# Unread matmuls in TensorE's waits between the layers, and averages that start before the last eviction

**Trace summary.** One profiled execution on the slowest core, in us unless ns is written; L12 is line 12 of the kernel. 1 busy time (PEld: TensorE's weight loads), 2 busy tenths in 40 slices (PEclk: granted clock), 3 DMA queues, 4 the chain that ended last, 5 costly groups with the idle time before them and its releaser, 6 DMA issues.

```text
span 3177.6 us, 121345 instructions
## 1 busy us (share of the span) xinstructions
PE 2803.5 (88%) x51470; PEld 1260.5 (40%) x51470; DVE 1487.9 (47%) x2696; ACT 1161.1 (37%) x1147; POOL 684.2 (22%) x2122
## 2 busy tenths in 40 slices
PE   0999979999799996999879998799987999889998
PEld 0254423355235442354324543234432345323443
DVE  5544445544445444554345544454544545345441
ACT  0433333433334233343333333333343333433334
POOL 2222212212122121221212222222121221222211
PEclk9999999999999998999999999999999999999998
DMA  7766498774977658777597785976768667787645
GB/s 269 211 185 185 159 353 209 196 195 161 334 194 205 191 178 329 191 203 206 191 312 187 183 224 207 297 188 178 221 249 265 184 182 200 289 244 187 168 125 214
DMA packets 115288, 687.17 MB, mean 216 GB/s; under 512 B 30976, under 2 KB 31616, under 8 KB 34048
## 3 DMA queue, kind: packets, MB, share of 16 engines
q0 software_dynamic: 56320, 339.54, 35.9%
q1 hardware_dynamic: 58368, 339.40, 35.0%
HBM read 136.95 MB, written 134.49 MB: 85 GB/s over the span
## 4 chain that ended last, share of the span: by engine, by line
PE 79%; DMA 11%; DVE 3%; issue 3%; ACT 2%; POOL 1%; SPq 1%; DVEq 0%; another core or an unknown queue 0%; POOLq 0%; ACTq 0%
PE psum L867 69%; PE psum L896 9%; DMA image<-x 6%; DMA out<-image 4%; DMA image<-image 1%; ACT image L543 1%; DVE stats L652 1%; ACT image L519 1%; PE psum L913 0%; POOL root L372 0%; SPq L278 0%; DVE raw_stats L622 0%; PE psum L979 0%; DVE agg L710 0%; DVE square_w L746 0%
## 5 line engine op out<-in xcount | busy, mean ns | idle before, releaser
L867 PE MATMUL psum<-image,square_w 64*32 64x512 f32 x40960 | 2262.7, 599 | 52.2 <-DVE square_w L746 43.0
L867 PEld LDWEIGHTS psum<-image,square_w 64*32 64x32 f32 x40960 | 1034.0, 107 | 1242.8 <-issue 1172.0
L527 ACT ACTIVATE image<-psum,square_offset 128x1024 f32<-128x1024 f32 x720 | 803.1, 1115 | 1459.6 <-PE psum L867 1290.1
L639 DVE BATCH_NORM_STATS2 stats<-image 128x6 f32<-128x512 f32 x720 | 499.5, 694 | 1035.6 <-ACT image L527 1029.4
L896 PE MATMUL psum<-image,diagonal_w 64*32 64x512 f32 x8192 | 489.7, 615 | 109.2 <-ACT image L543 78.9
L411 POOL DMA_DIRECT2D image<-image x360 | 177.7, 494 | 1524.4 <-PE psum L867 860.3
L640 DVE BATCH_NORM_STATS2 stats<-image 128x6 f32<-128x512 f32 x720 | 487.1, 677 | 0.0
L622 DVE BATCH_NORM_STATS2 raw_stats<-image 128x6 f32<-128x512 f32 x512 | 315.4, 680 | 326.6 <-DMA image<-x 313.3
L543 ACT ACTIVATE image<-psum,offset 128x1024 f32<-128x1024 f32 x232 | 250.7, 1112 | 369.0 <-PE psum L896 178.7
L896 PEld LDWEIGHTS psum<-image,diagonal_w 64*32 64x32 f32 x8192 | 171.4, 109 | 400.0 <-issue 220.3
L413 POOL DMA_DIRECT2D image<-image x360 | 176.4, 490 | 20.4 <-issue 18.2
(11 more groups left out here) (88 smaller groups left out, 582.2 us busy)
## 6 DMA issues: line engine op xcount, KB each, us to landing
image<-image SPq DMA_DIRECT2D x752, 259.0 KB, 5.2
image<-image POOLq DMA_DIRECT2D x744, 259.0 KB, 5.2
image<-x POOLq DMA_DIRECT2D x128, 1036.0 KB, 12.5
out<-image SPq DMA_DIRECT2D x128, 1024.0 KB, 12.2
image<-image SPq DMA_DIRECT2D x16, 194.2 KB, 5.5
image<-image POOLq DMA_DIRECT2D x16, 194.2 KB, 4.2
image<-image POOLq DMA_DIRECT2D x32, 64.8 KB, 4.5
image<-image SPq DMA_DIRECT2D x16, 64.8 KB, 6.0
```

Of the source, the lines that this page charges most:

```text
L527: nc.scalar.activation(image[:, u, 2 * m:2 * m + 2, at:at + W], psum[:, n % 4, :, :], ACT.Identity, bias=square_offset[:, :], scale=1.0).t ...
L639: nc.vector.bn_stats(stats[:, u, 2 * m, :], image[:, u, 2 * m, at:at + W])
L867: last = nc.tensor.matmul(psum[Q * cg:Q * cg + Q, n % 4, h, :], *p[t], start=(t == 0), stop=(t == taps(layer) - 1), tile_position=(SIDE * ...
```

**Timings so far.**

- median of three runs: 3170.92 us (3166.57 to 3175.3)
- profiled execution: 3179.69 us, its span 3177.6 us
- mean granted TensorE clock: 0.960
- TensorE matmul busy: 2803.5 us (88%)
- VectorE, ScalarE, GpSimd busy: 1487.9, 1161.1, 684.2 us
- chain that ended last: PE 79%, DMA 11%, DVE 3%, issue 3%, ACT 2%

**Computes.**

```python
def _gn(v, G=8, eps=1e-5):
    g = v.reshape(B_, G, C_ // G, H_, W_)
    m = jnp.mean(g, axis=(2, 3, 4), keepdims=True)
    s = jnp.var(g, axis=(2, 3, 4), keepdims=True)
    return ((g - m) / jnp.sqrt(s + eps)).reshape(v.shape)
...
x = x + _L0_conv_ref(_gn(x), L0_conv_w_experts, L0_conv_bias, L0_conv_fc_w, L0_conv_fc_b)
x = x + _L1_conv_ref(_gn(x), L1_conv_weight)
x = x + _L2_conv_ref(_gn(x), L2_conv_weight)
x = x + _L3_conv_ref(_gn(x), L3_conv_filter_w)
```

**Change tried.** A new function `keep_busy` issues products of two constants (`ones`, 128x128, and 288 columns of the experts' weights, float32) into a part of PSUM whose result nobody reads. `moments` issues four ahead of the averages and eight behind them, the head sixteen behind the routing's product. `moments` now stands ahead of the wait on the last eviction, and waits itself only on the eviction of half 29, whose bank the products overwrite. GpSimd, which had that eviction implied, now waits on it.

```diff
@@ -50,6 +50,7 @@
 DMA = 16
 SMALL_STEPS = 54
 WHOLE, LAST_PART = 0, 1
+IDLE_BEFORE, IDLE_BEHIND, IDLE_HEAD = 4, 8, 16
 DIRECT = HALVES - 2
 
 
@@ -484,6 +485,9 @@
                 level = pool.to_reg(img + 1)
                 pool.wait_ge(filled, 1)
                 pool.wait_ge(level_done, level)
+                level = pool.to_reg(evict_level(img, LAST - 1, HALVES - 1))
+                pool.wait_ge(filled, 1)
+                pool.wait_ge(evicted, level)
                 for n, u in enumerate([UNITS - 1, 0, 1, *range(UNITS - 2, 1, -1)]):
                     level_unit(img, n, u)
                     if n == 2:
@@ -971,12 +975,20 @@
                                                 tile_position=(SIDE, P - Q), skip_group_check=True)
                 last.then_inc(flat_done, 1)
 
+            def keep_busy(out, n):
+
+                for _ in range(n):
+                    nc.tensor.matmul(out, ones[:, :], expert_w[:, 0, :], start=True, stop=True, skip_group_check=True)
+
             def moments(img, layer):
 
+                pe.wait_ge(evicted, evict_level(img, layer - 1, HALVES - 3))
+                keep_busy(psum[:, 1, 0, 0:EXPERT_COLS], IDLE_BEFORE)
                 pe.wait_ge(early_done, square_layers(img, layer - 1))
                 nc.tensor.matmul(moments_ps, group_avg[:, WHOLE, :], early_agg[:, :], start=True, stop=False, skip_group_check=True)
                 pe.wait_ge(agg_done, layer_level(img, layer))
                 nc.tensor.matmul(moments_ps, group_avg[:, LAST_PART, :], agg[:, :], start=False, stop=True, skip_group_check=True).then_inc(mean_done, 1)
+                keep_busy(psum[:, 1, 0, 0:EXPERT_COLS], IDLE_BEHIND)
 
             def raw_group_mean(c):
 
@@ -1004,8 +1016,8 @@
                 pe.wait_ge(out_done, out_level(img, -1))
                 for layer in range(LAST):
                     if layer > 0:
+                        moments(img, layer)
                         pe.wait_ge(evicted, evict_level(img, layer - 1, HALVES - 1))
-                        moments(img, layer)
                         pe.wait_ge(weights_done, layer_level(img, layer))
                     for u in range(UNITS):
                         if u == 1:
@@ -1014,8 +1026,8 @@
                         if layer > 0 and u == 0:
                             flat_square(layer)
                         square_half(img, layer, u, 1)
+                moments(img, LAST)
                 pe.wait_ge(evicted, evict_level(img, LAST - 1, HALVES - 1))
-                moments(img, LAST)
                 pe.wait_ge(weights_done, layer_level(img, LAST))
                 for n in range(HALVES):
                     diagonal_half(img, n)
@@ -1026,6 +1038,7 @@
                 raw_group_mean(img + 1)
                 variance(img + 1)
                 routing_logits(img + 1)
+                keep_busy(psum[:, 3, 1, P:P + EXPERT_COLS], IDLE_HEAD)
                 pe.wait_ge(weights_done, layer_level(img + 1, 0))
                 flat_square(0)
```

**Effect.** Run time stayed within half a per cent, down by 0.26%.

The changed kernel takes 3167.28 us (median of 19 runs, 3162.77 to 3174.01), the kernel before 3176.06 us beside it (19 runs, 3166.57 to 3184.21): ratio 0.9974, 95% interval 0.9965 to 0.9982. The time fell by 9 us, where 14 us had been forecast from a time before of 3170.92 us, a median of three runs; against the 19 runs the forecast of 3157 us is a gain of 19 us. The measured time lies inside the range given, 3130 to 3180 us. The profiled execution has a span of 3168.6 us (before 3177.6) and a mean granted clock of 0.987 (before 0.960).

A forecast was written before the change was run, and what follows sets the result against it. TensorE was taken to bound the square layers, waiting between layers and returning at half clock. A gain of 60 us and a cost of 50 us were summed to about -12 us: 3157 us expected, between 3130 and 3180.

The forecast's parts named there:

- What bounds the kernel at the boundaries: Within the square layers TensorE never stops; between layers it waits for average, root and new weights, returning at half clock.
- The clock is held between the layers: Products in the waits between layers hold the clock, sparing 4 us at half clock in each square and diagonal layer.
- What the clock gives back: Half of the half-clock time in all layers, about 8.3 us an image; some 60 us remain over eight images.
- What the late starts cost: Products end after the weights: 25 us at layer boundaries and 25 us over seven heads between images.
- The sum: Whole kernel: -60 us from the clock and +50 us from late products, given as about -12 us.
- The boundaries of the layers: Eight products behind the averages end 1.2 us late in square layers, 0.7 us in the diagonal one, 25 us in all.
- The order alone: Dropping the wait on the last eviction ahead of the averages is worth nothing by itself, as the averages come later.
- The feared side: Weight loads show, a product takes 0.6 us instead of 0.48: another 1 us per boundary, 2 us per head, 3182 us.

**Why the forecast had the direction right and the gain too large.**

**What bounds the kernel at the boundaries: right.** The prediction said that TensorE bounds the square layers, waits between them for averages, root and weights, and comes back at half clock. The time from a stage's last matmul to the next weights is 239.7 us in sum before and 239.9 after, and what changed lies behind it. That TensorE never stops within the square layers was not quite so: in layer 0 it waited 7.4 us in sum for transfers before, which the prediction left out.

**The clock is held between the layers: right.** The 48 records behind the boundary fell from 5.38 to 2.81 us. Half clock within the work of layers 1 and 2 went from 67.5 us to none, and their work shortened by 34.5 us. The Trainium skill, page "TensorE: Matmul & The Clock Gate", section "HAM oscillation — how this bites in real kernels", puts the penalty at half of the throttled time; half of 67.5 us is 33.8 us (an estimate by that rule), and the trace agrees with its 34.5.

**What the clock gives back: 60 us forecast, 73.1 us measured**, as the work of all stages in sum (2846.9 to 2773.8 us). Of 151.6 us at half clock 17.4 are still there, all of them in the diagonal layer, where TensorE waits for evictions (79.0 us in sum); half of the 134.2 that went is 67.1. The prediction had put some 16 us an image at half clock, where 19.0 were on average; the first image's layer 0, which it counted in, has none. In layer 0 the work fell by 24.1 us, of which half clock accounts for 15.3 (half of 30.6). Waits for transfers differ by 6.4 us between the two traces (7.4 and 1.0). Among kernels without products at the head they go from 0.3 to 7.4 us, so these 6.4 need not be the change's. In the diagonal layer the prediction also reckoned with waits for transfers; neither trace has one of TensorE there.

**What the late starts cost: 50 us forecast, 64.1 us measured (59.4 at the boundaries and heads, 4.7 at the end of the program). This step failed, and in it the head**, the stretch between two images. The prediction put the head's sixteen products at 3.5 us beyond the weights, seven times, 25 us. The seven heads between images cost 33.6 us, 4.8 each, and an eighth head at the end of the program 4.7 more, 38.3 together; the prediction left that one out, although the span ends with it. The late start was mis-sized in two ways. The wait was read from the first of these heads, 6.42 us from the routing's product to the first product with new weights, and in four of the seven it was 5.15. And the products ran at half clock for longer than the 4 us assumed, 5.7 us at the first head, so sixteen took 10.8 us there. With eight at the head the kernel took 3147.6 us, with none 3148.8 us, with sixteen 3167.3 us.

**The sum came near by luck.** The terms make -60 + 50 = -10 us, given as about -12 and then as 3157 us, 14 under the time before. The measured terms make -73.1 + 64.1 = -9.0. Both were put too small, by 13 and by 14 us, and the two misses cancel. Of the distance to the forecast of 3157 us another 5 us are the time before: 3170.92 us in three runs, 3176.06 in 19.

**The boundaries of the layers: right in kind.** Eight products behind the averages were said to end 1.2 us late in the square layers and 0.7 us in the diagonal one. Measured: 1.2 us and 0.8 us beyond before, 25.8 us in sum where 25 had been put. With five of them the kernel took 3144.8 us at the same clock.

**The order alone: right.** Not waiting for the last eviction before the averages was said to be worth nothing by itself; with the new order and no products the kernel took 3176.2 us against 3175.6, ratio 0.9999.

**The main cause of the small gain.** The products hold TensorE's clock, which shortens the work by 73 us, and they spend most of it themselves, because too many of them stand ahead of matmuls whose weights are ready: 64 us, 38 of them at the heads. With five behind the averages and none at the head, nothing else changed, the kernel took 3121.4 us, ratio 0.9836 (0.9806 to 0.9866), 55 us under before where the change gained 9.

**The feared side didn't come.** A product was put at 0.48 us, 0.6 if the weight loads showed; eight took 4.06 us (553.23 to 557.29), 0.51 each. The price of that case was also added up wrong: 1 us at each of 24 boundaries and 2 us at each of seven heads are 38 us, which makes 3195 us and not the 3182 given.

**What to carry to other kernels.**

Filler work that holds a clock has to fit into the shortest instance of the wait it fills, so size it from the trace (shortest wait over the duration of one) and see that some idle time is left before the next real instruction: with 0.2 us left the square layers behind the boundaries kept full clock, and with products that ended late the kernel paid 1.2 us at each. Place part of it in idle time ahead, where it delays nothing: four products there were worth 39 us. Where the clock is already low when the wait begins, as at this head, filler runs at half speed and may cost more than it gives back.

**What the runs showed of the hardware.**

- Some 2.3 us of idle time at each boundary, then the averages and five products (2.7 us at full clock), kept the clock at some boundaries and lost it at others of the same kernel: 0.6 us at half clock in the work of layer 1 in sum, 60.0 us in that of layer 3. With four products in the idle time, layers 1 and 2 had none and layer 3 had 13.7.
- The granted clock rises while products of constants run, whose result nobody reads: at the head it went from 0.50 (455.4 to 460.0 us) to 1.00 (461.0 to 466.0) within them. The Trainium skill, page "TensorE: Matmul & The Clock Gate", section "What's actually happening", has "the default state is throttled, and activity releases the throttle"; the trace agrees, with real matmuls and with filler.
- A float32 product of 128x128 weights and 288 columns is two records, 0.25 us each at full clock. At the rate of the tiled matmuls, 8 x 53 ns for 512 columns, it would be 239 ns. Its weight load takes 190 ns (median of 832) and for the most part doesn't show; whether the missing 14 ns are its share is not shown.
- A wait for a transfer within a layer can cost the clock too: with eight products at the head, TensorE waited 3.23 us for one 15 us into a layer 0, and the clock behind it was 0.50 (1636.6 to 1640.0 us), 6.8 us in all. That the earlier start causes such waits is not shown.
